# Attention output transposed and divided on TensorE, eight probability buffers, key stacks in long runs and a new order of work, on 8 cores of a Trainium2 chip

## The chip, the cores and the metric

The kernel runs on 8 cores of one Trainium2 chip. No core talks to another: each takes one of 4 sequences and half of its queries. A core has TensorE (PE, matmuls; PEld is its weight load), VectorE (DVE), ScalarE (ACT), GpSimd (POOL) and SyncE (SP, which here only issues DMAs). The metric is the device time of the slowest core in microseconds. One profiled execution gives the rows below.

## What is computed

Input x is (4, 1024, 256) in float32. The layer is a "macaron" block: half a feed-forward network, attention, half a feed-forward network.

```python
x = x + 0.5 * ffn(layernorm(x))      # 256 -> 1024, exact gelu, -> 256, with biases
x = x + attn(layernorm(x))
x = x + 0.5 * ffn(layernorm(x))      # the same weights again

def attn(x):                         # 16 heads, 16 columns a head
    q = concat(heads(x @ Wq_sem.T), rope(heads(x @ Wq_geo.T)))
    k = concat(heads(x @ Wk_sem.T), rope(heads(x @ Wk_geo.T)))
    scores = where(causal, q k^T / 4, -big)
    return concat_heads(softmax(scores) @ heads(x @ Wv.T)) @ Wo.T
```

## The kernel before

**Tiles.** A core holds all 1024 tokens of its sequence (8 tiles of 128), computes the first feed-forward network, keys and values for all of them, and queries, attention and the second feed-forward network for its 512 own rows. Tokens go in two chunks of 512 (`t`, `c` = 0, 1). Matmuls of the networks and projections run three times on high and low halves (`mm3`, L749). The feed-forward network has `up f m` (a 128x512 piece of the hidden layer, gelu on ACT, a high copy on ACT, the low part on DVE) and `down f a half` (24 matmuls of 256 columns for one tile of 128 tokens in its two halves). `stats e`, `norm e` and `transpose e` are the layernorm of a pair of tiles (DVE sums, POOL power, DVE scale, PE transposes, ACT high copy, DVE low part).

**Attention.** Queries and keys are each split into three bf16 parts, stored to DRAM (`parts t i`) and loaded back as stacks `k_st` and `q_st` of 96 rows (`load_keys`, `load_queries`), with 8 rows of masks below (`mask_rows`, from POOL's DMA queue) and 3 rows that carry the negated maxima. In 8 stages (chunk `c`, group of four heads) the kernel first computes scores with queries on the partitions only for their row maxima (`maxima s k`: PE L867 and L871, DVE reduce L714 or L716), splits the maxima into three bf16 parts on POOL (`split_max`), turns them on PE (`max_rows`), copies them on ACT and writes them as rows with a DMA. Then `scores u` (PE L895, L898) computes the scores with keys on the partitions, ACT takes the exponential (L599) into one of four buffers `probs`, and `sums u` (L914) multiplies by values and ones: the output transposed, with its denominators, in `pv_ps`. Four heads fill 128 partitions: of each 32, 16 hold the output and 16 the denominator.

**The end of attention.** ACT copies a stage's result to `o_sb`, SP stores it to `o_d` and loads numerators and denominators back in another layout (`gather`, L400), DVE takes a reciprocal of 128x256 elements (L725), and POOL (first chunk) or DVE (second) multiplies and splits. Four `project a` steps follow, then layernorm and the second feed-forward network (`f` = 2, 3).

**What sets the order.** `ORDER_TEXT` is one list of steps, written out. Each engine and SP walk the same list and do their own part of each step, in that order and with no step overtaking another on its engine; semaphores join them. Steps that need a PSUM bank of `ring` take turns through three banks in the order of the list: turn n waits until the reader of turn n-3 is done. The first maxima step waits for the mask rows to have landed:

```python
                if idx == 0:
                    pe.wait_ge(rows_loaded, 16 * (1 + NCH))
                    pe.wait_ge(consts, 10)
```

Of the kernel before, what the change touches and what calls it, by code (L numbers as in the profile page):

```python
# [26 lines left out]
P = 128  # L27
# [31 lines left out]
GELU_RING, PROBS_RING = 3, 4  # L59
# [23 lines left out]
def max_items(c):  # L83
# [29 lines left out]
    stats 0-1, norm 0-1, weight 0, transpose 0-1, weight 1-4, up 0 0-2, half_bias, weight 5, stats 2, up 0 3-5,  # L113
    norm 2, up 0 6-7, down 0 0 0, base 0, stats 3, transpose 2, down 0 0 1, weight 6, down 0 1 0, weight 7,
    down 0 1 1, down 0 2 0-1, stats 4, norm 3, weight 8, norm 4, base 1, down 0 3 0, mask_rows, transpose 3,
    down 0 3 1, stats 5, transpose 4, norm 5, up 1 0-2, base 2, transpose 5, up 1 3-4, qkv 0 0, parts 0 0, constants,
    qkv 0 1, up 1 5-7, down 1 0 0, qkv 0 2, parts 0 1-2, qkv 0 3, down 1 0 1, down 1 1 0-1, down 1 2 0-1, parts 0 3,
# [10 lines left out]
    split_max 6, sums 13, maxima 5 8-9, scores 16, maxima 5 10, scores 17, maxima 5 11-12, sums 14-15, maxima 5 13,
    scores 18-19, maxima 6 0-2, own_rows 1, sums 16-18, max_rows 5, maxima 6 3-4, gather 1, scores 20, maxima 6 5,
    scores 21, maxima 6 6-7, sums 19, maxima 6 8, scores 22-23, maxima 6 9-11, scores 24, maxima 6 12, sums 20-23,  # L130
    maxima 6 13, scores 25, gather 2, maxima 7 0-1, scores 26, maxima 7 2, sums 24, scores 27, maxima 7 3-4,
    max_rows 6, scores 28, maxima 7 5, scores 29, attention 0 0, maxima 7 6-8, scores 30, sums 25-29, maxima 7 9,
    split_max 7, gather 3, maxima 7 10, scores 31-32, maxima 7 11-12, scores 33, maxima 7 13, sums 30-31,
    scores 34-35, sums 32-33, max_rows 7, scores 36-37, sums 34-35, attention 0 1, gather 4, scores 38, sums 36-37,
    scores 39-40, project 0, scores 41, sums 38-39, gather 5-6, scores 42, project 1, stats 8, scores 43, sums 40-41,
    scores 44-45, sums 42-43, norm 8, scores 46, transpose 8, scores 47, sums 44-45, base 8, sums 46-47, up 2 0,
    attention 1 0, up 2 1-5, attention 1 1, up 2 6-7, down 2 0 0, project 2-3, stats 9, down 2 0 1, down 2 1 0,
    norm 9, transpose 9, gather 7, store 0, down 2 1 1, up 3 0-7, down 3 0 0-1, down 3 1 0, store 1, down 3 1 1,
    base 9
# [34 lines left out]
def macaron(nc, x, w1t, w2t, wqkt, wvt, wot, b1, b2, cos, sin, q_rows, k_rows, out):  # L174
    with ExitStack() as ctx:
# [8 lines left out]
        o_d = nc.dram_tensor("o_d", (len(STAGES), P, QH), F32).ap()  # L184
# [19 lines left out]
        n_part = sb("n_part", [P, 2, NPART, GH * 2], BF16)  # L204
        n_row = sb("n_row", [NPART * GH * 2, HG, P], BF16)
# [9 lines left out]
        probs = [behind_h[:, n // 2, GH * (n % 2):GH * (n % 2 + 1), QH:CH] for n in range(PROBS_RING)]  # L215
# [3 lines left out]
        k_st = sb("k_st", [P, H, S], BF16)  # L219
# [208 lines left out]
        def _(pool):  # L428
# [577 lines left out]
```

## Time and profile before

| | us |
|---|---|
| median of 3 runs (slowest core) | 191.5 |
| the three runs | 193.04, 191.5, 191.0 |
| span of the profiled execution, slowest core (2) | 190.2 |
| spans of all cores in it | 185.5 to 190.2 |

The profiled execution has no time of its own beside its span: the runs shown are timed apart, and their median stands 1.3 us above the span, which holds what lies around it as well. All rows are of core 2 unless they say otherwise. An idle time in brackets stands before the row's instruction, with what ended it; "issue" there is a wait for which the profile shows no engine.

### The profile page before, as it was taken

The numbers are of one execution on the slowest core, as the hardware profiler recorded it, in microseconds if no ns is written. First come the engines' busy times: TensorE is split into PE (matmuls) and PEld (weight loads), VectorE is DVE, ScalarE is ACT, GpSimd is POOL, SyncE is SP. The second block draws the span as 40 slices with busy tenths as digits, with TensorE's granted clock in tenths as the row PEclk, the third lists the DMA queues.
The fourth block names the chain that finished last, engine by engine and source line by source line (L and its number), as shares of the span: only waits on it lengthen the run. The fifth ranks groups of instructions, "written<-read, shape, count | busy, mean of one in ns | idle before, by whom it ended". The sixth has DMA issues, their size and how long they took to land.

```text
span 190.2 us, 3880 instructions; the slowest of 8 cores (185.5 to 190.2 us)
## 1 busy us (share of the span) xinstructions
PE 166.1 (87%) x1512; PEld 131.7 (69%) x1512; DVE 125.2 (66%) x238; ACT 99.1 (52%) x175; POOL 54.7 (29%) x104
## 2 busy tenths in 40 slices
PE   0489959999999998788999469999999999968993
PEld 0377859987899986565667236656666768967993
DVE  2744783877866465888999545999996046775340
ACT  3458853048584123233766325665869888641840
POOL 1304758962273620251520100010433131004000
PEclk9999996999999999969999957999999999999999
DMA  5996710067022349983478911000100111000101
GB/s 159 185 283 190 273 41 3 0 72 36 3 83 85 103 127 130 176 215 89 118 130 147 153 35 34 15 20 25 60 28 33 29 59 55 31 0 0 55 3 55
DMA packets 15690, 15.87 MB, mean 83 GB/s; under 512 B 1928, under 2 KB 14600, under 8 KB 15672
## 3 DMA queue, kind: packets, MB, share of 16 engines
q1 hardware_dynamic: 14712, 15.13, 32.4%
q0 software_dynamic: 816, 0.49, 3.6%
q8 instruction: 12, 0.20, 0.4%
q14 instruction: 6, 0.05, 0.1%
q10 hardware_dynamic: 144, 0.00, 0.0%
HBM read 12.13 MB, written 3.93 MB: 84 GB/s over the span
## 4 chain that ended last, share of the span: by engine, by line
PE 65%; DVE 10%; ACT 6%; DMA 6%; issue 4%; SPq 4%; POOL 3%; ACTq 0%; DVEq 0%; POOLq 0%
PE ring L749 18%; PE bank L749 12%; PE pv_ps L914 10%; PE bank L895 9%; PE ring L867 9%; DMA hb<-in_b 6%; SPq L407 2%; PE bank L898 2%; ACT g L558 2%; SPq L339 2%; DVE nmax L714 1%; PE ring L871 1%; POOL w L438 1%; DVE xn L643 1%; DVE res L690 1%
## 5 line engine op out<-in xcount | busy, mean ns | idle before, releaser
L599 ACT ACTIVATE behind_h<-bank 128x1024 f32<-128x1024 f32 (+3 forms) x48 | 37.7, 809 | 20.1 <-PE bank L898 14.3
L716 DVE TENSOR_REDUCE pmax<-ring 128x1 f32<-128x512 f32 (+1 forms) x56 | 35.3, 684 | 8.3 <-PE ring L867 6.4
L749 PE MATMUL ring<-xt,w 128*128 128x512 f32 (+1 forms) x192 | 37.2, 352 | 1.5 <-DVE xt L656 1.5
L749 PEld LDWEIGHTS ring<-xt,w 128*128 128x128 f32 x192 | 30.6, 196 | 7.0 <-issue 1.9
L867 PE MATMUL ring<-k_st,q_st 104*128 104x512 bf16 (+1 forms) x96 | 29.4, 358 | 6.3 <-issue 4.1
L661 DVE TENSOR_TENSOR h<-g,h 128x512 fp32r<-128x512 f32 (+1 forms) x32 | 19.2, 612 | 15.2 <-ACT h L548 15.2
L895 PE MATMUL bank<-q_st,k_st 107*128 107x256 bf16 (+3 forms) x192 | 27.1, 251 | 0.0
L749 PE MATMUL bank<-w,h 128*128 128x256 f32 x192 | 25.6, 293 | 0.0
L749 PEld LDWEIGHTS bank<-w,h 128*128 128x128 f32 x192 | 24.8, 199 | 0.5 <-DVE h L661 0.2
L558 ACT ACTIVATE g<-ring,b_sb 128x512 f32<-128x512 f32 (+1 forms) x32 | 18.5, 579 | 6.2 <-PE ring L749 5.1
L895 PEld LDWEIGHTS bank<-q_st,k_st 107*128 107x128 bf16 x192 | 17.4, 100 | 5.9 <-ACT behind_h L599 1.1
L914 PE MATMUL pv_ps<-behind_h,va 128*32 128x256 f32 (+3 forms) x384 | 20.6, 340 | 0.3 <-ACT behind_h L599 0.3
L867 PEld LDWEIGHTS ring<-k_st,q_st 104*128 104x128 bf16 x96 | 9.0, 99 | 14.4 <-issue 6.1
L898 PE MATMUL bank<-mask_t_bf,ident_bf 128*128 128x64 bf16 x128 | 16.6, 197 | 0.0
L548 ACT ACTIVATE h<-g 128x512 fp32r<-128x512 f32 (+1 forms) x32 | 16.2, 518 | 0.0
L914 PEld LDWEIGHTS pv_ps<-behind_h,va 128*32 128x32 f32 x384 | 10.4, 112 | 8.1 <-issue 3.2
L714 DVE TENSOR_REDUCE nmax<-ring 128x1 f32<-128x512 f32 (+1 forms) x24 | 15.1, 683 | 0.3
L485 POOL CAST n_part<-nmax 128x8 bf16<-128x8 f32 x8 | 1.5, 191 | 41.8 <-DVE nmax L719 34.9
L871 PE MATMUL ring<-mask_bf,ident_bf 128*128 128x128 bf16 x64 | 13.4, 221 | 0.0
L643 DVE TENSOR_SCALAR xn<-x,mv,rstd 128x256 f32<-128x256 f32 x20 | 9.8, 531 | 5.3 <-POOL rstd L433 5.3
L749 PE MATMUL ring<-w,h 128*128 128x256 f32 x96 | 12.3, 281 | 0.6 <-DVE x L677 0.6
L898 PEld LDWEIGHTS bank<-mask_t_bf,ident_bf 128*128 128x128 bf16 x128 | 11.8, 100 | 0.9 <-issue 0.3
(85 smaller groups left out, 209.0 us busy)
## 6 DMA issues: line engine op xcount, KB each, us to landing
k_parts_d<-k_parts SPq DMA_DIRECT2D x4, 384.0 KB, 2.6
q_st<-q_parts_d SPq DMA_DIRECT2D x12, 96.0 KB, 3.4
k_st<-k_parts_d SPq DMA_DIRECT2D x2, 576.0 KB, 7.6
x<-in_x SPq DMA_DIRECT2D x4, 256.0 KB, 6.3
stage<-in_w1t SPq DMA_DIRECT2D x4, 256.0 KB, 5.6
stage<-in_w2t SPq DMA_DIRECT2D x2, 512.0 KB, 9.7
o_d<-o_sb SPq DMA_DIRECT2D x8, 128.0 KB, 1.7
q_parts_d<-q_parts SPq DMA_DIRECT2D x4, 192.0 KB, 2.5
```

The source lines that it names most:

```text
L548: nc.scalar.activation(h[:, 0, m, ffn_cols(f)], g[:, (MT * f + m) % GELU_RING, 0:CH if f < 2 else QH], ACT.Copy).then_inc(h_hi, 1)
L558: nc.scalar.activation(g[:, (MT * f + m) % GELU_RING, 0:CH if f < 2 else QH], hid_ps(f, m), ACT.Gelu, bias=b1_sb[:, m:m + 1]).then_inc(gel ...
L599: nc.scalar.activation(probs[u % PROBS_RING][:, :, 0:w], st_ps[u % 2][:, :, 0:w], ACT.Exp, scale=SCALE).then_inc(exp_done, 1)
L661: nc.vector.tensor_tensor(h[:, 1, m, ffn_cols(f)], g[:, (MT * f + m) % GELU_RING, 0:CH if f < 2 else QH], h[:, 0, m, ffn_cols(f)].bitcast( ...
L714: nc.vector.tensor_reduce(nmax[:, s, hs, i], src, axis=AX.X, op=ALU.max, negate=True).then_inc(max_done, 1)
L716: nc.vector.tensor_reduce(pmax[:, grp, hs, i - 2, piece], src, axis=AX.X, op=ALU.max).then_inc(max_done, 1)
L749: done = nc.tensor.matmul(out, w(pw), acts(pa), start=first and n == 0, stop=last and n == len(PASSES) - 1)
L867: last = nc.tensor.matmul(dst, q_st[0:ROWS_S, c, GH * grp + hd, P * (i % 2):P * (i % 2 + 1)], k_st[0:ROWS_S, GH * grp + hd, k0:k0 + w], st ...
L871: last = nc.tensor.matmul(own, ident_bf[:], mask_bf[:].rearrange("p (b c) -> p b c", c=BLK), start=False, stop=True)
L895: last = nc.tensor.matmul(st_ps[u % 2][:, n, 0:w], k_st[0:ROWS_M, GH * grp + n, P * j:P * (j + 1)], q_st[0:ROWS_M, c, GH * grp + n, q0:QH] ...
L898: last = nc.tensor.matmul(st_ps[u % 2][:, n, 0:BLK], ident_bf[:], mask_t_bf[:, j % 2], start=False, stop=True)
L914: last = nc.tensor.matmul(pv_ps[VW * n:VW * (n + 1), s % 2, q0:QH], va[:, j, GH * grp + n, :], probs[u % PROBS_RING][:, n, 0:w], start=j = ...
```

## The change

It does six things.

1. The output no longer goes through DRAM. `divide s` turns a stage's `o_sb` on PE (two transposes of 128x128), DVE takes the reciprocal of 128x8 denominators and multiplies 128x2x64 elements out of PSUM into `heads_q`. `attention c k` turns `heads_q` back (two transposes), ACT makes the high copy and DVE the low part. Both take turns in `ring`. `o_d`, its 8 stores and 16 loads, the four large reciprocals and POOL's part are gone.
2. `PROBS_RING` is 8 instead of 4. The four new buffers share memory with the hidden layer's columns for the second network, whose first high copy now waits for all sums.
3. `n_part` is 128 columns wide, cleared once, so `max_rows` loads 128 columns instead of 24. `n_row` has 2 buffers instead of 4.
4. `k_st` is laid out as chunk, head, key: a load of keys has one run of 4 KB or 12 KB a row where it had runs of 1 KB. The mask rows become four DMAs instead of three.
5. The output is stored in four DMAs instead of two, and the bias `hb2` is loaded ahead of the last two token tiles.
6. `ORDER_TEXT` is rewritten throughout.

```diff
-GELU_RING, PROBS_RING = 3, 4
+GELU_RING, PROBS_RING = 3, 8
...
-    down 1 3 0, stats 6, down 1 3 1, base 3, load_keys 0 0, stats 7, load_queries 0 0-1, norm 6, values 0 0, norm 7,
-    values 0 1, transpose 6-7, load_keys 0 1, maxima 0 0-1, qkv 1 0, parts 1 0, maxima 0 2, qkv 1 1, values 1 0,
...
+    qkv 0 3, down 1 0 1, down 1 1 0, parts 0 3, down 1 1 1, stats 6, down 1 2 0, load_keys 0 0, down 1 2 1,
+    down 1 3 0, norm 6, load_queries 0 0, down 1 3 1, mask_rows, stats 7, transpose 6, values 0 0,
+    load_keys 0 1, values 0 1, norm 7, maxima 0 0, load_queries 0 1, transpose 7, maxima 0 1-2, qkv 1 0,
+    parts 1 0, qkv 1 1-2, values 1 0, maxima 0 3-4, parts 1 1-2, maxima 0 5, qkv 1 3, values 1 1, maxima 1 0,
...
-        n_part = sb("n_part", [P, 2, NPART, GH * 2], BF16)
-        n_row = sb("n_row", [NPART * GH * 2, HG, P], BF16)
+        n_part = sb("n_part", [P, 2, P], BF16)
+        n_row = sb("n_row", [NPART * GH * 2, 2, P], BF16)
...
-        k_st = sb("k_st", [P, H, S], BF16)
+        k_st = sb("k_st", [P, NCH, H, CH], BF16)
...
-                    src = k_parts_d[t].rearrange("n (r h) q -> (n r) h q", h=H)[0:DH * len(kp), GH * g0:GH * g1]
-                    sp.dma_start(k_st[rows, GH * g0:GH * g1, CH * t:CH * (t + 1)], src).then_inc(keys_loaded[t][n], 16)
+                    src = k_parts_d[t].rearrange("n (r h) q -> (n r) (h q)", h=H)[0:DH * len(kp), GH * CH * g0:GH * CH * g1]
+                    sp.dma_start(k_st[rows, t, GH * g0:GH * g1, :].rearrange("p h q -> p (h q)"), src).then_inc(keys_loaded[t][n], 16)
...
                 for c in range(NCH):
+                    nc.gpsimd.dma_start(k_st[ROWS:ROWS_M, c], k_src[:, c].unsqueeze(1).broadcast_to([ROWS_M - ROWS, H, CH])
+                                        ).then_inc(rows_loaded, 16)
...
+            def divide(s):
+                c, grp = STAGES[s]
...
+                dve.wait_ge(o_turned, s + 1)
+                nc.vector.reciprocal(rden[:, s % 2], o_ps(s)[:, :, :, DH]).then_inc(rden_ready, 1)
+                dve.wait_ge(rden_ready, s + 1)
+                place = heads_q[:, :, GH * DH * grp:GH * DH * (grp + 1)].rearrange("p a (h d) -> p a h d", d=DH)
+                nc.vector.tensor_tensor(place, o_ps(s)[:, :, :, 0:DH], rden[:, s % 2].unsqueeze(3).broadcast_to([P, QH // P, GH, DH]),
+                                        ALU.mult).then_inc(divided, 1)
...
             def attention(c, k):
...
+                n, cols = KT * c + k, slice(QH * c, QH * (c + 1))
                 dve.wait_ge(att_hi, n + 1)
+                nc.vector.tensor_tensor(att[:, 1, k, cols], att_ps(c, k), att[:, 0, k, cols].bitcast(F32), ALU.subtract).then_inc(att_lo, 1)
...
-                    pe.wait_ge(rows_loaded, 16 * (1 + NCH))
+                    pe.wait_ge(rows_loaded, 16 * 2 * NCH)
...
+            def divide(s):
+
+                pe.wait_ge(o_ready, s + 1)
+                bank_free("divide", s)
+                for a in range(QH // P):
+                    last = nc.tensor.transpose(o_ps(s)[:, a].rearrange("p h w -> p (h w)"), o_sb[:, s % 2, P * a:P * (a + 1)], ident[:])
+                last.then_inc(o_turned, 1)
```

On POOL, between the first and the second chunk of the first network. The rows of before, where `mask_rows` stands after the base of the second pair of tiles (`rstd` is `norm`, `x<-x,hb` is `base`, `k_parts` and `q_parts` are `parts 0 i`):

```order
L450 TENSOR_TENSOR x<-x,hb 128x256
L515 DMA k_st<-in_k_rows 11x16x1024 [waits w_lo,w1_lo]
L519 DMA q_st<-in_q_rows 8x16x256 x2
L431 TENSOR_SCALAR rstd<-mv 128x2 [waits mean_ready]
```

And POOL of the change, where the same DMAs are issued:

```order
L458 TENSOR_TENSOR k_parts<-res,k_parts 128x512 [waits part1] x2
L458 TENSOR_TENSOR q_parts<-res,q_parts 128x256 [waits part1] x2
L425 TENSOR_SCALAR rstd<-mv 128x2 [waits mean_ready]
L427 TENSOR_TENSOR rstd<-rstd,neg_half 128x2 [waits ve_ready]
L506 DMA k_st<-in_k_rows 11x16x512 [waits w_lo,w1_lo]
L508 DMA q_st<-in_q_rows 8x16x256
L506 DMA k_st<-in_k_rows 11x16x512
L508 DMA q_st<-in_q_rows 8x16x256
L425 TENSOR_SCALAR rstd<-mv 128x2 [waits mean_ready]
```

The mask rows have moved from behind `norm 4` to behind `norm 6`, past all of POOL's part of `parts 0`.

On PE, at the end of the first network, before (`bank<-w,h` is `down 1`, `wv` is `values 0`, `xn` is `transpose`, `k_st,q_st` is `maxima`):

```order
L749 MATMUL bank<-w,h 128x256 x23
L749 MATMUL ring<-wv,xt 128x256 [waits gelu_done,w_lo,xt_lo]
L749 MATMUL ring<-wv,xt 128x256 x11
L749 MATMUL ring<-wv,xt 128x256 [waits res_ready]
L749 MATMUL ring<-wv,xt 128x256 x11
L790 MATMUL ring<-ident,xn 128x128 [waits rope_step,xn_ready]
L790 MATMUL ring<-ident,xn 128x128 x3
L790 MATMUL ring<-ident,xn 128x128 [waits v_evac,xn_ready]
L790 MATMUL ring<-ident,xn 128x128 x3
L867 MATMUL ring<-k_st,q_st 128x256 [waits consts,rows_loaded,v_evac,queries_loaded0_0,keys_loaded0_0]
```

and in the change:

```order
L745 MATMUL bank<-w,h 128x256 x23
L790 MATMUL ring<-ident,xn 128x128 [waits gelu_done,xn_ready]
L790 MATMUL ring<-ident,xn 128x128 x3
L745 MATMUL ring<-wv,xt 128x256 [waits gelu_done,w_lo,xt_lo]
L745 MATMUL ring<-wv,xt 128x256 x11
L745 MATMUL ring<-wv,xt 128x256 [waits rope_step]
L745 MATMUL ring<-wv,xt 128x256 x11
L867 MATMUL ring<-k_st,q_st 128x256 [waits consts,rows_loaded,xt_lo,queries_loaded0_0,keys_loaded0_0]
L871 MATMUL ring<-mask_bf,ident_bf 128x2x64
L867 MATMUL ring<-k_st,q_st 128x256
L871 MATMUL ring<-mask_bf,ident_bf 128x2x64
L790 MATMUL ring<-ident,xn 128x128 [waits v_evac,xn_ready]
```

The first maxima step, with its wait for the mask rows, now stands ahead of `transpose 7` instead of behind it.

On SP, the loads of the second chunk's keys and queries for groups 1 to 3, before:

```order
L382 DMA q_st<-n_row 3x8x128 [waits n_row_ready]
L371 DMA q_st<-q_parts_d 16x3072 [waits w_lo,parts_stored3,parts_stored2]
L371 DMA q_st<-q_parts_d 16x3072 x5
L389 DMA o_d<-o_sb 128x256 [waits o_ready]
L382 DMA q_st<-n_row 3x8x128 [waits n_row_ready]
L358 DMA k_st<-k_parts_d 48x12x512 [waits w_lo,parts_stored1,parts_stored0]
L358 DMA k_st<-k_parts_d 32x12x512
L358 DMA k_st<-k_parts_d 16x12x512
```

and in the change:

```order
L394 DMA q_st<-n_row 3x8x128 [waits n_row_ready]
L383 DMA q_st<-q_parts_d 16x3072 [waits w_lo,parts_stored3,parts_stored2]
L383 DMA q_st<-q_parts_d 16x3072 x5
L394 DMA q_st<-n_row 3x8x128 [waits n_row_ready]
L370 DMA k_st<-k_parts_d 48x6144 [waits w_lo,parts_stored1,parts_stored0]
L370 DMA k_st<-k_parts_d 32x6144
L370 DMA k_st<-k_parts_d 16x6144
```

The keys keep their place behind two rows of maxima; the store of the output between them is gone.

## Rows read from the trace of the kernel before

**Rows 1.** The page's head: busy time, then the clock in 40 slices.
```profile
PE 166.1 (87%) x1512; PEld 131.7 (69%) x1512; DVE 125.2 (66%) x238; ACT 99.1 (52%) x175; POOL 54.7 (29%) x104
PEclk9999996999999999969999957999999999999999
```

**Rows 2.** Spans and mean granted clock of two cores.
```profile
core 2: 190.2 us, clock 0.964
core 4: 185.5 us, clock 0.982
```

**Rows 3.** The longest waits of PE: total, times, longest in us.
```profile
PE bank L790 <- DVE xn L643: 8.5, 2, 6.4
PE ring L867 <- issue: 4.1, 1, 4.1
PE ring L749 <- DVE att L732: 2.1, 1, 2.1
```

**Rows 4.** PE's timeline, 22 to 30 us: start, length in us, the work.
```profile
26.85 0.66 PE L790 MATMUL bank<-ident,xn 128*128 128x128 f32 x4 [2.03 <-DVE xn L643]
```

**Rows 5.** POOL's timeline, 14 to 26 us.
```profile
20.14 1.01 POOL L443 TENSOR_SCALAR hb<-hb 128x256 f32<-128x256 f32 x1 [3.68 <-DMA hb<-in_b]
```

**Rows 6.** The mask rows: POOL's timeline, then the DMA view (median to landing).
```profile
37.74 0.88 POOL L515 DMA_DIRECT2D k_st<-in_k_rows  x1
38.62 1.19 POOL L519 DMA_DIRECT2D q_st<-in_q_rows  x2
...
q_st<-in_q_rows POOLq DMA_DIRECT2D x2, 64.0 KB, 9.0
```

**Rows 7.** PE's timeline, 57 to 74 us.
```profile
57.12 10.45 PE L749 MATMUL bank<-w,h 128*128 128x256 f32 x84
67.41 3.04 PE L749 MATMUL ring<-wv,xt 128*128 128x256 f32 x24
71.40 0.66 PE L790 MATMUL ring<-ident,xn 128*128 128x128 f32 x4 [0.52 <-DVE xn L643]
73.56 1.63 PE L749 MATMUL ring<-xt,wqk 128*128 128x512 f32 x6 [0.70 <-DVE xt L656]
```

**Rows 8.** From down's end to the normed power: DVE's and POOL's timelines.
```profile
67.61 0.76 DVE L677 SCALAR_TENSOR_TENSOR x<-bank,x 128x256 f32<-128x256 f32 x2 [3.55 <-PE bank L749]
...
69.84 0.73 POOL L433 TENSOR_TENSOR rstd<-rstd,neg_half 128x2 f32<-128x2 f32 x1
```

**Rows 9.** SP's timeline, 60 to 106 us: its loads of stacks.
```profile
72.78 1.41 SPq L358 DMA_DIRECT2D k_st<-k_parts_d  x3
...
99.18 1.44 SPq L358 DMA_DIRECT2D k_st<-k_parts_d  x3
```

**Rows 10.** Key loads of 70 to 90 and of 95 to 112 us: landing, min/median/max.
```profile
DMA to landing us min/median/max: 3.1/5.9/10.1
DMA to landing us min/median/max: 7.5/9.4/10.6
```

**Rows 11.** Windows: busy time of each engine, then PEclk, DMA share, GB/s.
```profile
70.00:75.00 5.00, 3.78 (x26) 2.71 (x24) 3.32 (x7) 1.68 (x3) 0.57 (x1) 1.00 0.79 130
106.00:115.00 9.00, 4.91 (x52) 2.77 (x48) 3.38 (x6) 2.09 (x4) 0.78 (x4) 0.72 0.44 75
```

**Rows 12.** DVE's timeline, 86 to 112 us.
```profile
86.82 11.55 DVE L714 TENSOR_REDUCE nmax<-ring 128x2 f32<-128x512 f32 x18
98.41 8.81 DVE L716 TENSOR_REDUCE pmax<-ring 128x1 f32<-128x512 f32 x14
```

**Rows 13.** The chain of waits: four transposes on PE, and units of sums.
```profile
37.58 0.44 PE bank L790 x4
153.25 1.00 PE pv_ps L914 x16
```

**Rows 14.** The end of attention: DVE and PE, 165 to 176 us.
```profile
165.07 1.75 DVE L725 RECIPROCAL den<-den 128x256 f32<-128x256 f32 x1
168.24 1.69 PE L749 MATMUL ring<-wo,att 128*128 128x256 f32 x12 [2.11 <-DVE att L732]
```

More of the change, by code:

```diff
@@ L112 @@
 ORDER_TEXT = """
[L113 to L117, printed above, removed]
@@ L128 @@
[L128 to L132, printed above, removed]
@@ L133 @@
[L133 to L137, printed above, removed]
@@ new lines @@
+    split_max 0, max_rows 0, maxima 1 1, parts 1 3, maxima 1 2, load_keys 1 0, load_queries 1 0, maxima 1 3-5,
+    maxima 2 0-1, scores 0, maxima 2 2-3, split_max 1, max_rows 1, maxima 2 4, scores 1, maxima 2 5, scores 2,
+    maxima 3 0-1, scores 3, maxima 3 2, sums 0, maxima 3 3, sums 1, load_queries 1 1, max_rows 2, maxima 3 4,
+    scores 4, maxima 3 5, scores 5, split_max 2, maxima 4 0, sums 2-3, split_max 3, maxima 4 1-2, scores 6-7,
+    divide 0, maxima 4 3, sums 4, maxima 4 4, load_keys 1 1, scores 8, maxima 4 5-6, sums 5-7, maxima 4 7,
@@ new lines @@
+    scores 9, maxima 4 8-9, sums 8, maxima 4 10, max_rows 3, divide 1, scores 10, maxima 4 11-13, scores 11,
+    sums 9-10, split_max 4, maxima 5 0, sums 11, maxima 5 1, scores 12, divide 2, max_rows 4, maxima 5 2,
+    scores 13, maxima 5 3-4, attention 0 0, sums 12, maxima 5 5-6, scores 14, maxima 5 7, scores 15,
+    maxima 5 8, sums 13-14, scores 16, maxima 5 9-10, sums 15, scores 17, maxima 5 11, split_max 5,
+    maxima 5 12, scores 18, own_rows 0-1, maxima 5 13, maxima 6 0, sums 16-17, scores 19, maxima 6 1,
@@ new lines @@
+    scores 20, maxima 6 2, divide 3, max_rows 5, sums 18-19, maxima 6 3, scores 21, maxima 6 4, scores 22,
+    maxima 6 5-6, scores 23, maxima 6 7, scores 24, maxima 6 8, scores 25, maxima 6 9, sums 20-23, maxima 6 10,
+    scores 26, maxima 6 11-12, scores 27, maxima 6 13, sums 24, maxima 7 0, attention 0 1, scores 28,
+    maxima 7 1, sums 25-26, maxima 7 2, max_rows 6, scores 29, maxima 7 3, scores 30, maxima 7 4-6, sums 27-28,
+    split_max 6, maxima 7 7, scores 31, maxima 7 8, scores 32, divide 4, maxima 7 9, sums 29-31, maxima 7 10,
@@ new lines @@
+    scores 33, maxima 7 11, scores 34, maxima 7 12-13, sums 32, divide 5, scores 35, split_max 7, project 0,
+    scores 36, project 1, max_rows 7, scores 37, stats 8, attention 1 0, scores 38, sums 33-36, norm 8,
+    scores 39, store 0, scores 40, sums 37-39, scores 41-42, sums 40, transpose 8, divide 6, scores 43-44,
+    sums 41-42, scores 45, sums 43, scores 46-47, up 2 0-1, sums 44-47, up 2 2, base 8, divide 7, up 2 3-4,
+    attention 1 1, up 2 5-6, project 2-3, stats 9, up 2 7, norm 9, down 2 0 0-1, down 2 1 0, transpose 9,
@@ L140 @@
+    store 1, down 2 1 1, up 3 0-1, base 9, up 3 2-6, store 2, up 3 7, down 3 0 0-1, store 3, down 3 1 0-1
 """
@@ L166, in takes_turn @@
         return which[0] >= 2 and which[2] == 0
-    return name in ("up", "qkv", "values", "maxima", "max_rows", "project") or (name == "transpose" and which[0] >= 6)
+    return name in ("up", "qkv", "values", "maxima", "max_rows", "divide", "attention", "project") or (name == "transpose" and which[0] >= 6)
 TURNS = [step for step in ORDER if takes_turn(*step)]
@@ L770, in bank_free @@
                     pe.wait_ge(x2_ready, which[0] + 1)
+                elif name == "divide":
+                    pe.wait_ge(divided, which[0] + 1)
+                elif name == "attention":
+                    pe.wait_ge(att_lo, KT * which[0] + which[1] + 1)
                 elif name == "transpose":
@@ L928, in _ @@
             does = dict(transpose=transpose, up=up, down=down, qkv=qkv, values=values, maxima=maxima, max_rows=max_rows, scores=scores,
-                        sums=sums, project=project)
+                        sums=sums, divide=divide, attention=attention, project=project)
             for name, *which in ORDER:
```

137 lines of the change are left out of this document (59 added, 78 removed).

## The prediction, as it was put on record

> **What bounds the kernel now.** I read the page's head first: PE is busy for 166.1 of 190.2 us and no other engine for more than 131.7, so PE's order of work sets the end, and the gain to be had is its 24 us of idle time and its slow clock [rows 1]. Then the cores: core 4 ends 4.7 us before core 2 with a clock of 0.982 against 0.964 [rows 2], so part of the slowest core's time is clock. Then PE's waits [rows 3]: the start (6.4), the end of a DMA that no engine stands for (4.1), the last attention chain (2.1). Last the timelines around these, for what comes late. Between them one stretch is bound by DVE: from 86.8 to 107 us it reduces maxima back to back, 18 in 11.55 and 14 in 8.81 us, 0.64 each [rows 12].
>
> **The sum**, against the profiled span of 190.2 us. The runs' median stands 1.3 us above it, and I add that at the end.
>
> *The early bias.* PE idles for 2.03 us ahead of `transpose 2` [rows 4]. Behind that wait stands POOL's chain: it sat 3.68 us until the bias landed and scaled it only at 20.14 [rows 5]; the weight's low part and `norm 2` are queued behind. In the change the bias is loaded ahead of the last 512 KB of tokens, and `norm 2` is ready while PE still multiplies. The idle 2.0 goes. The clock shows 6 tenths in the slice from 28.5 to 33.3 us, behind this gap [rows 1]: 4.75 us at some 0.65 lose 1.4 to 1.7 us, of which I take 1.4 back. **-3.4**. Late next would be the low parts of the hidden layer on DVE, which PE takes one by one, so nothing more.
>
> *The mask rows.* This is the step that decides. In the kernel before their three DMAs are issued at 37.7 us and nobody waits: the first starts at 37.74, the last at about 39.2, and it lands 9.0 later, so all are there 10.5 us after the first issue [rows 6]. They are needed at 72 us. In the change POOL reaches them only behind `parts 0 3` and `norm 6`. Call E the end of `down 1 1 1` on PE: 48 matmuls of `down` follow it, 84 take 10.3 us, so E is 67.6 - 5.9 = 61.7 [rows 7]. From the end of a `down` to the end of `norm` the rows show 67.57 to 70.57, 3.0 us [rows 8]. So the first mask DMA is issued at E + 3.0, and if the four land like the three did, all are there at E + 13.5. PE reaches `maxima 0 0` after those 48 matmuls (5.9), one `transpose` (0.44, [rows 13]) and `values 0` (2.9, [rows 7]): E + 9.25. It waits at least 4.25 us, and behind it in PE's queue stand `transpose 7`, all projections of chunk 1, and so their stores, loads and stages 4 to 7. Before, `transpose 7` came first and nothing was late. The bounds: below, 4.25 us (or none, rival 1); above, the mask rows share the DMA engines with the stack loads that SP issues at the same time, and those last until their last key load has landed, 73.7 + 10.1 = 83.8 = E + 22.1 [rows 9, 10], a wait of 12.9. The engines are busy 0.79 of the time in 70 to 75 us already [rows 11]. I take 5.5, nearer to the row of the mask rows themselves, since most of their data moves before SP's large loads begin. After such a gap PE runs slow, as behind the one at 106.75 [rows 11]; it is partly waiting there anyway, so I add 1.0. **+6.5**.
>
> *Projections of chunk 1.* Between `qkv 1 0` and the rope of `qkv 1 1` stood a maxima step (0.64 on DVE [rows 12]); now none. One ACT copy is no longer behind `values` either. **-0.8**.
>
> *Divides in the DVE-bound stretch.* Two of the eight come before `maxima 5 0`. No row shows them. A reciprocal of 256 columns takes 1.75 us [rows 14]; 8 columns of it are worth 0.05, and with the multiplication of 128 columns the pair costs at least two short instructions, some 0.3; above, 1.75. The nearest row is a reduction of 512 columns from PSUM, 0.64 [rows 12]; I take 0.55 each. **+1.1**.
>
> *The wait for keys.* PE idles 4.1 us at 106.75 before `maxima 5 0` [rows 3]. SP issued the keys of chunk 1, groups 1 to 3, at 99.18 [rows 9], and the last of the three DMAs took 10.6 us to land [rows 10]. In the change the store of the output ahead of them is gone, so they are issued some 0.9 us earlier relative to DVE's maxima, while PE arrives 1.1 later. The wait is 4.1 - 2.0 = 2.1 if they land as slowly, and 0 if they land in 7.5 like the first [rows 10]; with runs of 12 KB I take 0.8. **-3.3**. Clock behind it: 0.72 over 9 us in 106 to 115 us [rows 11] loses 2.5; a wait of 0.8 should not bring it down. **-2.5**.
>
> *PE's own work from there to the last sums.* Added: divides 2 to 6 and three `attention` steps, 16 transposes, at 0.11 (four take 0.44 [rows 13]), 1.8. Taken off: two units of sums now stand ahead of `maxima 5 0`, in DVE's stretch, at 0.5 each (16 matmuls, two units, in 1.00 [rows 13]). **+0.8**.
>
> *The end.* Before, the last output goes to DRAM and back, waits for 1.75 us of reciprocal [rows 14], and PE idles 2.1 us ahead of `project 2` [rows 3]; for a further wait behind it I take 0.6, the size of those in [rows 7]. Now the chain is two turns on PE, two short DVE instructions and two copies. DVE has it behind a low part, so I leave 0.3 of waiting, and 4 transposes cost 0.5: 2.7 - 0.8 = **-1.9**.
>
> *At nothing:* eight probability buffers (no wait for an exponential is among the long ones of [rows 3]); 128 columns of `n_part` (a load on PE runs beside matmuls); the divides' banks (their readers are the same DVE that paces the maxima). If DVE fell behind, each divide would hold a bank of three and cost PE its own length.
>
> 190.2 - 3.4 + 6.5 - 0.8 + 1.1 - 3.3 - 2.5 + 0.8 - 1.9 = 186.7 us of span, **188.0 us** by the runs, 1.8% less than 191.5.
>
> **Rivals.**
>
> 1. *No wait for the mask rows.* They land by E + 9.25: less than 6.3 us after their first issue, where 10.5 were seen [rows 6]. For it: the runs on the key side are now half as long and four DMAs could spread better. Against: the same bytes to the same 11 partitions, beside other traffic. Time: 188.0 - 6.5 = 181.5.
>
> 2. *The mask rows starve: slower than before.* The place is `maxima 0 0`, the price the whole upper bound: they finish only when SP's key and query loads have drained, a wait of 12.9, 7.4 more than forecast: 195.4, slower by 2%. It decides against the change from a wait of 9.0 us on (191.5), and by over 1% from 10.9. For it: the DMA share is 0.79 in 70 to 75 us without the mask rows [rows 11], and the key loads' runs grow to 12 KB while POOL's stay at 1 KB. Against: the loads of group 0 are short, and the large ones are issued some 7 us after E, when the mask rows have been moving for 3. The Trainium skill, "DMA: Bandwidth & Descriptors", section "Queues, rings and completion order", says that a DMA engine serves the queues that have work in turn and takes a whole packet from one before it goes to the next. By that rule alone SP's longer runs would each hold up POOL's short ones, which is this rival; no row of this kernel has both queues busy at once, so the trace neither bears it out nor speaks against it.
>
> 3. *The order costs elsewhere.* The new interleaving of scores, sums and divides makes PE wait for banks or exponentials in the 43 us from 115 on, where it now waits for nothing. I see no such place, but 8 divides and 4 `attention` steps at 0.5 each would be 4 to 5 us: 192.5.
>
> **Chances.** Forecast (a wait of 3.5 to 8 us) 0.52; rival 1 0.15; rival 2 (a wait above 8) 0.25; rival 3 0.08. About 1% is what a measurement of this kernel can tell from no change: faster by over 1% is below 189.6, slower above 193.4. Faster: rival 1 and the two thirds of the forecast with a wait below 7.1, 0.50. Same: the rest of the forecast and the short end of rival 2, with half of rival 3, 0.30. Slower: 0.20. The range runs from 182.5, which leaves out most of rival 1, to 195, which leaves out the upper end of rival 2. The forecast's own range is 186 to 190.5.
>
> **What the profile after would show.** Right: PE waits 4 to 8 us at the maxima line (L867) near 70 us, and the wait ends with a DMA; `transpose 7` and the chunk's projections follow; no gap of 2 us before 27 us; at `maxima 5 0` a wait under 1.5 us and a granted clock of 1.00 behind it; `project 2` within 6 us of the last sums; DVE's reciprocals of 8 columns under 0.2 us. Wrong: no wait near 70 (rival 1), or one over 9 (rival 2), or new waits of PE for DVE or ACT from 115 on (rival 3). If the key loads still take over 10 us to land, their wait stays at 2 or more and brings the clock down with it.

## The result: 208.9 us, 9% slower

The changed kernel takes 208.9 us (median of six runs, 207.1 to 209.7), the kernel before 191.7 in the same comparison: a ratio of 1.088, interval 1.083 to 1.093. Forecast were 188.0 and a range of 182.5 to 195. Where executions fell into a slower state of the chip (one of these six, and two of the four of the first kernel of experiment 3, whose others took 198.0 and 200.0 us), the ratio leaves them out and the median does not. The profiled execution took 207.06, its slowest cores (0 and 6) 205.3 us. The head of its page, of core 6, to hold against [rows 1]:

```profile
PE 168.2 (82%) x1536; PEld 133.5 (65%) x1536; DVE 126.1 (61%) x250; ACT 98.7 (48%) x175; POOL 54.9 (27%) x102
PEclk9999888999999985556999999999999999999999
```

PE is busy 2 us longer and the span is 15 longer: what was lost is idle time, with four slices of low clock in the middle. The cores agree within 2.7 us, so it is no accident of one core. All further rows of this kernel are of core 0. PE's longest waits, total, times and longest, for [rows 3]:

```profile
PE ring L867 <- issue: 18.9, 2, 18.7
PE bank L790 <- DVE xn L634: 7.6, 1, 7.6
```

The wait of 4.1 for keys is gone from this list and that for `att` too. In their place stands one of 18.7 us, and PE's timeline (start, length) says where:

```profile
68.20 3.11 PE L745 MATMUL ring<-wv,xt 128*128 128x256 f32 x24
90.05 0.37 PE L867 MATMUL ring<-k_st,q_st 104*128 104x256 bf16 x1 [18.74 <-issue]
```

That is `maxima 0 0` behind `values 0`, the wait on the mask rows. It is 15.6 to 19.1 us on the eight cores. POOL's timeline of the same stretch shows the end of `norm 6` and the four mask row DMAs:

```profile
64.51 0.72 POOL L427 TENSOR_TENSOR rstd<-rstd,neg_half 128x2 f32<-128x2 f32 x1
70.11 0.88 POOL L506 DMA_DIRECT2D k_st<-in_k_rows  x1 [4.89 <-issue]
70.99 0.62 POOL L508 DMA_DIRECT2D q_st<-in_q_rows  x1
71.59 0.61 POOL L506 DMA_DIRECT2D k_st<-in_k_rows  x1
72.17 0.62 POOL L508 DMA_DIRECT2D q_st<-in_q_rows  x1
```

Two things are off at once. POOL is done with `norm 6` at 65.2, but starts the first DMA 4.9 us later, for no reason that the profile names. And from there the last DMA lands only at 89.9 (issued at 72.17, landing 17.7 us later), 19.7 us after the first issue: the DMA view gives the medians to landing, where [rows 6] had 9.0.

```profile
k_st<-in_k_rows POOLq DMA_DIRECT2D x2, 176.0 KB, 16.0
q_st<-in_q_rows POOLq DMA_DIRECT2D x2, 64.0 KB, 17.2
```

What they met is in SP's timeline: the loads of group 0 from 63.1 us on, and from 68.9 the large ones of groups 1 to 3.

```profile
63.11 1.33 SPq L370 DMA_DIRECT2D k_st<-k_parts_d  x3
66.13 2.62 SPq L383 DMA_DIRECT2D q_st<-q_parts_d  x6
68.86 2.27 SPq L370 DMA_DIRECT2D k_st<-k_parts_d  x3
```

The DMA view of 84 to 89 us, by then with SP's queue (q1) all but empty:

```profile
q0 software_dynamic: 577, 0.24, 113.0%
q1 hardware_dynamic: 11, 0.00, 3.6%
```

Half of the mask rows' 0.49 MB was moved only then (a share can pass 100%, as it adds up the times of packets). And no packet of POOL's queue (q0) moved before 76.6 us, 6.5 us after the first issue; on the eight cores it is 3.8 to 7.7 us, where it was 1.5 in the kernel before. So the rows first stood still while SP's loads were moved, the large ones issued from 68.9 us on, then shared the engines with them, and then moved the rest alone.

Behind the gap the clock is low, as [rows 11] had shown. Windows: busy times of PE, PEld, DVE, ACT and POOL, then clock, DMA share, GB/s.

```profile
80.00:90.00 10.00, 0.00 (x0) 0.00 (x0) 0.00 (x0) 0.00 (x0) 0.00 (x0) 0.50 1.12 89
90.00:108.00 18.00, 14.59 (x78) 11.53 (x79) 11.76 (x21) 5.50 (x12) 3.88 (x8) 0.77 0.17 55
```

### The profile page after: what moved, and what is told of

Its sections match the earlier page's. It is cut to its first block, busy times and chain, and to the rows that moved or that the text cites. A ratio compares the mean times of both kernels' runs of the same rounds, so it can differ in the third digit from the quotient of the medians.

```text
span 205.3 us, 3929 instructions; the slowest of 8 cores (202.6 to 205.3 us)
## 1 busy us (share of the span) xinstructions
PE 168.2 (82%) x1536; PEld 133.5 (65%) x1536; DVE 126.1 (61%) x250; ACT 98.7 (48%) x175; POOL 54.9 (27%) x102
## 4 chain that ended last, share of the span: by engine, by line
PE 52%; DVE 15%; issue 12%; DMA 9%; ACT 7%; SPq 4%; POOL 0%; ACTq 0%; DVEq 0%
PE ring L745 15%; PE pv_ps L913 9%; PE bank L894 8%; PE ring L867 8%; DMA x<-in_x 5%; PE bank L745 5%; DVE nmax L705 3%; DVE h L652 3%; DVE res L681 2%; ACT h L539 2%; DMA q_st<-q_parts_d 2%; PE bank L897 2%; ACT g L549 2%; SPq L351 1%; PE ring L871 1%
## 5 line engine op out<-in xcount | busy, mean ns | idle before, releaser
L867 PE MATMUL ring<-k_st,q_st 104*128 104x512 bf16 (+1 forms) x96 | 30.2, 355 | 23.2 <-issue 19.1
L745 PE MATMUL ring<-xt,w 128*128 128x512 f32 (+1 forms) x192 | 39.7, 362 | 1.5 <-DVE xt L647 1.5
L707 DVE TENSOR_REDUCE pmax<-ring 128x1 f32<-128x512 f32 (+1 forms) x56 | 36.4, 686 | 3.3 <-PE ring L867 1.6
L745 PEld LDWEIGHTS ring<-xt,w 128*128 128x128 f32 x192 | 31.8, 201 | 6.9 <-DVE w L641 1.9
L652 DVE TENSOR_TENSOR h<-g,h 128x512 fp32r<-128x512 f32 (+1 forms) x32 | 20.9, 672 | 14.2 <-ACT h L539 14.0
L894 PE MATMUL bank<-q_st,k_st 107*128 107x256 bf16 (+3 forms) x192 | 26.4, 246 | 0.0
L549 ACT ACTIVATE g<-ring,b_sb 128x512 f32<-128x512 f32 (+1 forms) x32 | 18.5, 581 | 13.5 <-PE ring L745 11.4
L894 PEld LDWEIGHTS bank<-q_st,k_st 107*128 107x128 bf16 x192 | 17.2, 98 | 4.9 <-ACT behind_h L590 1.1
L531 ACT ACTIVATE xt<-ring 128x512 fp32r<-128x512 f32 x4 | 2.4, 599 | 30.3 <-PE ring L790 30.3
L634 DVE TENSOR_SCALAR xn<-x,mv,rstd 128x256 f32<-128x256 f32 x20 | 11.5, 617 | 7.7 <-POOL rstd L427 7.7
L539 ACT ACTIVATE h<-g 128x512 fp32r<-128x512 f32 (+1 forms) x32 | 16.1, 518 | 0.0
L897 PE MATMUL bank<-mask_t_bf,ident_bf 128*128 128x64 bf16 x128 | 15.9, 193 | 0.0
L624 DVE BATCH_NORM_STATS2 stats<-x 128x6 f32<-128x256 f32 x20 | 7.5, 417 | 10.3 <-DMA x<-in_x 10.1
```

What stands on the lines that cost most here:

```text
L539: nc.scalar.activation(h[:, 0, m, ffn_cols(f)], g[:, (MT * f + m) % GELU_RING, 0:CH if f < 2 else QH], ACT.Copy).then_inc(h_hi, 1)
L549: nc.scalar.activation(g[:, (MT * f + m) % GELU_RING, 0:CH if f < 2 else QH], hid_ps(f, m), ACT.Gelu, bias=b1_sb[:, m:m + 1]).then_inc(gel ...
L652: nc.vector.tensor_tensor(h[:, 1, m, ffn_cols(f)], g[:, (MT * f + m) % GELU_RING, 0:CH if f < 2 else QH], h[:, 0, m, ffn_cols(f)].bitcast( ...
L707: nc.vector.tensor_reduce(pmax[:, grp, hs, i - 2, piece], src, axis=AX.X, op=ALU.max).then_inc(max_done, 1)
L745: done = nc.tensor.matmul(out, w(pw), acts(pa), start=first and n == 0, stop=last and n == len(PASSES) - 1)
L867: last = nc.tensor.matmul(dst, q_st[0:ROWS_S, c, GH * grp + hd, P * (i % 2):P * (i % 2 + 1)], k_st[0:ROWS_S, k0 // CH, GH * grp + hd, k0 % ...
```

## Where the time lies, stage by stage

To compare kernels whose cores differ by 3 us, I read six marks of PE's timeline on each of the eight cores and took the median: the end of the last `down` of the first network, the first matmul of `maxima 0 0`, `2 0`, `5 0` and `6 0`, and the end of the last `sums`; then the span. Each column is the time from the mark before, in us. "Rows early" and "old front" are experiments that follow; the row of old front is of its second measurement.

| kernel | first network | to maxima 0 0 | to 2 0 | to 5 0 | to 6 0 | to last sums | to the end | span |
|---|---|---|---|---|---|---|---|---|
| before | 65.9 | 4.6 | 17.5 | 20.4 | 12.0 | 35.7 | 31.7 | 187.9 |
| after | 68.4 | 20.9 | 20.1 | 19.1 | 9.6 | 39.2 | 27.3 | 204.5 |
| rows early | 69.5 | 3.6 | 18.1 | 19.6 | 9.5 | 39.2 | 27.2 | 186.8 |
| old front | 65.9 | 4.6 | 17.8 | 19.7 | 9.6 | 39.2 | 27.2 | 184.0 |

(The medians are of marks, so a row adds up within 0.3 only.)

## Experiments

**1. The mask rows alone.** One step of the order is moved back, once in the changed kernel, and once, the other way, in the kernel before:

```diff
-    ... constants, weight 8, transpose 4 ... down 1 3 1, mask_rows, stats 7
+    ... constants, weight 8, mask_rows, transpose 4 ... down 1 3 1, stats 7
```
```diff
-    base 1, down 0 3 0, mask_rows, transpose 3 ... norm 6, values 0 0
+    base 1, down 0 3 0, transpose 3 ... norm 6, mask_rows, values 0 0
```

> The changed kernel with one step moved back: mask_rows stands behind weight 8, early in the second chunk of the first network, instead of behind norm 6. Theory A, the wait for the mask rows and the slow clock behind it are the whole loss: the wait of 18.7 us goes, and of the clock (0.76 and 0.83 in the 20 us behind the wait) about 3.4 us come back: 208.9 - 22.1 = 186.8, range 184 to 189. Rival B, the rest of the new order costs as well: over 191.7, some 195.

> The kernel before with one step moved: mask_rows stands behind norm 6. Theory A (the move alone makes the loss): norm 6 ends at about 70.6 us, the DMAs land 10.5 to 18 us later, PE would be at the maxima at 72.1 us, so it waits 9 to 17 us and runs at a slow clock behind it: 203 to 213 us. Rival C (the long runs of the key loads make most of the wait): the keys of this kernel are loaded in runs of 1 KB, so the rows land 10.5 us after the first issue as they do alone, a wait of 9: about 202. Rival B: the move costs little here, under 196.

Rows early: **190.9 us**, ratio 0.997 (0.993 to 1.001). The kernel before with late rows: **201.9 us**, ratio 1.055 (1.049 to 1.061). So the place of this one step costs 18 us in the changed kernel (208.9 - 190.9) and 10.4 in the kernel before. It is the whole of the loss; but rows early gives no gain either, which theory A's 186.8 had expected. The kernel before with late rows stays just below the 203 to 213 of its theory A, and so does PE's wait, 8.9 us on the slowest core (3) and 7.2 to 10.9 on the eight, where 9 to 17 were expected:

```profile
PE ring L867 <- DMA q_st<-q_parts_d: 8.9, 1, 8.9
```

On this core the last to land is the queries of group 0 (80.2 us, the mask rows 79.5): the mask rows delay SP's loads too, not only the other way round. In this kernel POOL has no pause ahead of the DMA (65.30 behind a `norm 6` that ends at 65.34), so that pause belongs to the changed kernel.

**2. Which part of the wait is the fight for the DMA engines, and whether long runs are to blame.** In one kernel the key stack gets its old layout, with runs of 1 KB; in the other SP holds the large load of keys until the rows are in.

```diff
-        k_st = sb("k_st", [P, NCH, H, CH], BF16)
+        k_st = sb("k_st", [P, H, NCH, CH], BF16)[:].rearrange("p h c q -> p c h q")
...
-                    src = k_parts_d[t].rearrange("n (r h) q -> (n r) (h q)", h=H)[0:DH * len(kp), GH * CH * g0:GH * CH * g1]
+                    src = k_parts_d[t].rearrange("n (r h) q -> (n r) h q", h=H)[0:DH * len(kp), GH * g0:GH * g1]
```
```diff
                 sp.wait_ge(w_lo, WO)
+                if (t, n) == (0, 1):
+                    sp.wait_ge(rows_loaded, 16 * 2 * NCH)
```

> The changed kernel with the key stack in the old layout, so that each load of keys has runs of 1 KB instead of 4 or 12 KB; mask_rows stays late. Theory C (a DMA engine takes one packet from each queue in turn, so long packets of SP's queue hold up POOL's short ones): the rows land in at most 13 us instead of 18, and the wait falls from 18.7 to 10 to 13 us: about 202. Rival D (the bytes of both queues add up, whatever the length of the runs): the wait stays at 17 to 20, 208 to 211.

> The changed kernel with SP holding the large key load (keys 0 1, and the queries behind it) until all mask rows have landed. Theory T1 (the two queues fight for the DMA engines): alone the rows land 10.5 us after their first issue, as in the kernel before, so at 70.1 + 10.5 = 80.6 us; the wait falls from 18.7 to 9.3: 199 to 201 us, with the keys landing before they are needed. Rival T2 (POOL's queue is slow at this place on its own account): the wait stays at 15 to 19 and the keys come late as well, 209 or more.

Short runs: **209.4 us** (1.096, 1.091 to 1.100), as slow as the changed kernel. PE's wait is 17.7 on the slowest core, and 17.7 is the median over the cores in both kernels. Held loads: **199.8 us** (1.046, 1.042 to 1.050), 9.1 less than the changed kernel, and the rows land as fast as they do alone, 10.1 us from the first issue to the last landing. The DMA view with short runs:

```profile
k_st<-in_k_rows POOLq DMA_DIRECT2D x2, 176.0 KB, 13.5
q_st<-in_q_rows POOLq DMA_DIRECT2D x2, 64.0 KB, 15.4
```

and with held loads, with PE's wait and POOL's first DMA of that kernel:

```profile
k_st<-in_k_rows POOLq DMA_DIRECT2D x2, 176.0 KB, 7.0
q_st<-in_q_rows POOLq DMA_DIRECT2D x2, 64.0 KB, 7.4
```
```profile
PE ring L869 <- issue: 8.3, 1, 8.3
```
```profile
71.59 0.88 POOL L508 DMA_DIRECT2D k_st<-in_k_rows  x1 [4.09 <-issue]
```

So the fight with the large loads costs some 9 us: theory T1 holds. It does not hang on the length of SP's runs: theory C falls, and the time and the wait are those of rival D. SP's queue in the DMA view of 62 to 92 us (packets, MB, share), in the changed kernel and with short runs:

```profile
q1 hardware_dynamic: 1072, 2.56, 54.7%
```
```profile
q1 hardware_dynamic: 2416, 2.56, 52.1%
```

The Trainium skill ("DMA: Bandwidth & Descriptors", section "Queues, rings and completion order") says that an engine drains a whole packet, typically of some 9 to 17 descriptors, from one queue before it switches. The packets that the profile counts were less than half as long with short runs, and the rows gained nothing; whether they are the packets of that rule, no run here shows. The 4.1 us pause of POOL stays when the large loads are held, so it isn't their doing.

**3. How late is too late.** The rows are issued directly behind `parts 0 3`, ahead of `norm 6`; then the same with SP's hold.

```diff
-    parts 0 3, down 1 1 1, stats 6 ... down 1 3 1, mask_rows, stats 7
+    parts 0 3, mask_rows, down 1 1 1, stats 6 ... down 1 3 1, stats 7
```

> The changed kernel with mask_rows directly behind parts 0 3 on POOL, ahead of norm 6, so at 62.6 us on POOL instead of 65.2. Theory W (POOL's first DMA there stands 4.9 us because of something that belongs to the later place): no gap here, the rows are issued at 62.6 and land 10.5 to 15 us later, at 73 to 78; PE is there at 71.3 and waits 2 to 7 us: 192 to 197. Rival X (the gap comes with the DMA step wherever it stands late): issued at 67, landing at 80 to 85, 200 to 204.

> The same, and SP holds keys 0 1 until the mask rows have landed. If the queues' fight is the rest of the wait, the rows land 8 to 10.5 us after their issue, at 71 to 73, and PE waits at most 2 us: 190 to 193. If the wait comes from POOL's queue alone, as in e9_rows_mid.

**200.9 us** (1.040, 1.029 to 1.051) and **197.2 us** (1.031, 1.024 to 1.037), both slower than expected. The 200.9 lies in rival X's range, but not for its reason: POOL's pause is gone, on every core, as theory W has it, and what missed is W's landing time (16.1 to 17.5 us from the first issue to the last landing on cores 4 to 7, not 10.5 to 15). In the second kernel the last additions of `parts 0 3` and the DMA read

```profile
63.45 0.67 POOL L460 TENSOR_TENSOR q_parts<-res,q_parts 128x256 bf16<-128x256 f32 x1 [2.60 <-ACT q_parts L577]
64.10 0.88 POOL L508 DMA_DIRECT2D k_st<-in_k_rows  x1
```

But even with the large loads held, the rows needed 10.0 and 12.1 us to land (medians), 16.5 from the first issue to the last landing, and PE still waited 8.0:

```profile
PE ring L869 <- DMA q_st<-q_parts_d: 8.0, 1, 8.0
```

Now the rows run beside SP's loads of group 0 (issued from 64.6 us on), and each slows the other: the queries of group 0 take 7.9 us to land (median) instead of 2.7 in the changed kernel, and the last of them and of the rows land within 0.2 us of each other. My 2 us had counted the large loads as the only traffic.

**4. Why rows early gains nothing.** By the table, rows early is 3.6 us better than the kernel before from `maxima 0 0` on (113.7 against 117.3 us) and 1.0 on the way there, and 3.6 worse in the first network. So the order of the kernel before is taken up to `maxima 0 0`, and the new one from there; everything else is as changed.

> The changed kernel with the order of the kernel before up to the first maxima step (early mask rows, both transposes of pair 6-7 and all three stack loads of the first chunk ahead of maxima 0 0), and the new order from there. Theory F (the new front of the order costs time, the rest gains): the median core reaches the maxima at 73.1 us in the changed kernel with early rows and at 70.5 in the kernel before, and from there to the end takes 113.7 against 117.3: so 191.5 - 3.6 = 187.9, with transpose 7 out of the second part 187.5; range 186.5 to 188.5. Rival G (what the new order gains behind the maxima hangs on its front): 190 to 191.5, as with early rows alone.

**188.0 us** (0.986, 0.979 to 0.993), just as theory F says. Measured once more:

> The kernel of e5_old_front again, to narrow its interval: 188.0, ratio 0.98 to 0.985 to the kernel before.

**187.5 us**, ratio 0.980 (0.974 to 0.986). This is the fastest version of the study and beats both kernels. PE's longest waits in it:

```profile
PE bank L789 <- DVE xn L633: 7.3, 2, 6.9
PE ring L866 <- DVE res L695: 2.1, 1, 2.1
PE ring L744 <- DVE xt L646: 1.5, 1, 1.5
PE ring L866 <- issue: 0.9, 2, 0.7
```

What is left is the start and the wait for the rope of chunk 1; the wait for keys is at 0.7.

**5. The new front.** Two tries at what makes it slow: the bias load back in its old place, and `weight 8` with the mask rows earlier (by 5.6 us on POOL of the slowest cores, not by the 12 that were written down), both on rows early.

```diff
-            sp.dma_start(hb2[:], b2.partition_broadcast(P)).then_inc(hb2_loaded, 16)
             for e in range(2, TILES // 2):
                 load_tokens(e)
+            sp.dma_start(hb2[:], b2.partition_broadcast(P)).then_inc(hb2_loaded, 16)
```
```diff
-    weight 6-7, down 0 3 0-1 ... constants, weight 8, transpose 4
+    weight 6-8, down 0 3 0, mask_rows, down 0 3 1 ... constants, transpose 4
```

> The changed kernel with early mask rows, and the load of the bias hb2 back behind the last two token tiles. Theory of the prediction (the early bias is worth 3.4 us): 190.9 + 3.4 = 194.3. Rival (the idle 2.0 us before transpose 2 stood on one core of the profiled execution alone, where seven others had 0.4 to 0.8): 190.9, at most 191.6.

> The changed kernel with weight 8 directly behind weight 7 and mask_rows behind down 0 3 0, some 12 us earlier than behind the old place of weight 8. With the rows behind weight 8 DVE's rope addition took 3.00 us instead of 0.56 while POOL worked off its delayed additions, and PE idled 1.6 us for it. Theory P (POOL's pile-up causes that): the 1.6 us go, 189.3, range 188.7 to 190. Rival: the pile-up meets other work of DVE, 190.5 to 191.5.

Bias late: **192.1 us** (1.003, 1.000 to 1.007) beside 0.997 (0.993 to 1.001) with the early load. The intervals just touch; a gain of 3.4 us is excluded, one of 1 us is not. The first network, where the gain was to be, takes 69.3 us with the late load and 69.5 with the early one (the mark of the table above). Rows earlier: **193.5 us** (1.014, 1.005 to 1.023), worse than either expectation. The trace says why. POOL:

```profile
36.98 2.40 POOL L432 TENSOR_TENSOR wqk<-stage,wqk 128x1024 fp32r<-128x1024 f32 x1
39.32 1.36 POOL L432 TENSOR_TENSOR wv<-stage,wv 128x512 fp32r<-128x512 f32 x1
...
45.73 0.72 POOL L427 TENSOR_TENSOR rstd<-rstd,neg_half 128x2 f32<-128x2 f32 x1
```

DVE beside it, and PE:

```profile
37.05 3.78 DVE L634 TENSOR_SCALAR xn<-x,mv,rstd 128x256 f32<-128x256 f32 x2 [0.56 <-POOL rstd L427]
...
46.48 0.99 DVE L634 TENSOR_SCALAR xn<-x,mv,rstd 128x256 f32<-128x256 f32 x2 [3.99 <-POOL rstd L427]
```
```profile
47.53 1.12 PE L790 MATMUL bank<-ident,xn 128*128 128x128 f32 x4 [2.64 <-DVE xn L634]
```

A pair of DVE's scalings takes 3.78 us instead of 0.73, until POOL's two weight additions are over; then `norm 5` stands on POOL behind the third addition and four DMAs, and PE waits 2.6 us for it. In rows early the same happens with the rope's addition:

```profile
51.02 2.83 POOL L444 TENSOR_TENSOR x<-x,hb 128x256 f32<-128x256 f32 x4
```
```profile
51.46 3.00 DVE L684 TENSOR_TENSOR rot<-rot,res 128x512 f32<-128x512 f32 x1
```
```profile
54.49 0.63 ACT L571 ACTIVATE k_parts<-rot 128x512 bf16<-128x512 f32 x1 [4.44 <-DVE rot L684]
55.03 0.67 ACT L549 ACTIVATE g<-ring,b_sb 128x512 f32<-128x512 f32 x1
```
```profile
55.75 1.67 PE L745 MATMUL ring<-xt,w 128*128 128x512 f32 x6 [1.58 <-ACT g L549]
```

DVE's 0.69 become 3.00, ACT waits for it with its copy and the gelu behind, and PE idles 1.58 for that gelu. So moving the rows cures one wait, and what POOL does for them makes the next.

**6. New code in the old order, and short runs on the fastest version.** All of the new code runs in the order of the kernel before, `divide s` put in behind each stage's sums; and the old-front kernel gets the short runs of experiment 2.

> All of the new code (transposes and division on TensorE, eight buffers, 128 columns of n_part, long runs, early bias, four stores) with the order of the kernel before, the divide steps put in behind each stage's sums. Theory O (the order makes the gain behind the maxima, the code alone adds 24 transposes): + 2.6 of transposes, + 1.3 of divides in DVE's stretch, - 2.7 for the last chain, - 0.9 for the store ahead of the key load: 191 to 193. Rival M (the code makes the gain): 187 to 189.

> The same with the key stack in the old layout (runs of 1 KB). Theory L (the long runs shorten the wait for the keys of chunk 1): in the late kernel they took it from 0.88 to 0.30 us, and the stage around it from 21.47 to 20.55, so 188.0 + 0.9 = 188.9. Rival (the run length changes nothing that PE waits for here): within 0.3 of 188.0.

Old order: **193.7 us** (1.014, 1.007 to 1.022), a little above 191 to 193. Short runs on the old front: **188.8 us** (0.986, 0.980 to 0.992) beside 187.5; the intervals overlap, the sign and size are theory L's, and on the median core PE idles 1.6 us in the stage up to `maxima 5 0` with short runs and 0.9 with long ones. So the new code alone costs 2 us, and the new order from `maxima 0 0` on gains 6 on it. The long runs may be worth about 1, which the overlapping intervals leave open.

## The prediction's steps against the runs

The forecast was 188.0 and the result 208.9. The term of the mask rows is short by 11.5 us of that (6.5 against 18.0, 208.9 - 190.9), all the other terms together by 9.4: they summed to -10.0, and rows early stands at -0.6.

*The mask rows, +6.5: the step that failed.* The mechanism, its place and its waiter were right; its size was wrong, and the true wait of 18.7 lies even above the upper bound of 12.9. In parts, on core 0: the issue came at E + 7.8 (70.1 with E = 62.3) instead of E + 3.0; the rows needed 19.7 us from the first issue to the last landing instead of 10.5; PE was there at E + 9.0, as computed: 7.8 + 19.7 - 9.0 is 18.5, and PE starts 0.2 later. The late issue, 4.8 us, is POOL's pause of 4.9, for which the prediction had no term; the other 9.2 are the transfer's. SP's large loads came at E + 6.6, as said, but now ahead of the rows and not 3 us behind them. Rival 2 named what happened, but its bound (the rows finish when "SP's key and query loads have drained") left out that half of the rows' bytes still had to be moved after SP's queue was empty, at the 47 GB/s of that stretch. The choice of 5.5 rested on "most of their data moves before SP's large loads begin", which no row showed. Rival 2 also weighed the length of runs, for which experiment 2 shows no effect, and had POOL's "stay at 1 KB"; those on the key side were halved from 2 KB (`11x16x1024` to `11x16x512`), as rival 1 has it. I gave rival 2 a chance of 0.25; with [rows 11] at 0.79 before any mask row was in flight, it deserved the larger one.

*The early bias, -3.4: the second step that failed.* The idle 2.03 us of [rows 4] is one core's. On the other cores of the same execution the wait at that place is 0.4 to 0.8 us. The core was the slowest by its clock and this gap, and a mend for what befell one core leaves the next slowest at 188.5. I read the cores for their clock only. Besides, the new front is slower by itself: the first network ends 2.4 us later than before on the median core.

*Projections of chunk 1, -0.8:* with the stage before it, 21.7 us in rows early against 22.1: -0.4.

*Divides in DVE's stretch, +1.1:* the pair takes 0.20 and 0.29, near the 0.55 taken. DVE's timeline:

```profile
127.06 0.21 DVE L719 RECIPROCAL rden<-ring 128x8 f32<-128x8 f32 x1
127.31 0.29 DVE L722 TENSOR_TENSOR heads_q<-ring,rden 128x128 f32<-128x128 f32 x1
```

Two of them stand ahead of `maxima 5 0`: 1.0.

*The wait for keys, -3.3, and the clock behind it, -2.5:* right in kind, the second too large. PE's idle time in the stage that ends at `maxima 5 0` fell from 3.6 to 0.8 us on the median core, -2.8. PE's row at `maxima 5 0` has a wait of 0.18:

```profile
129.33 0.38 PE L867 MATMUL ring<-k_st,q_st 104*128 104x512 bf16 x1 [0.18 <-issue]
```

The loads themselves still take 7.5 to 9.5 us on core 0, so the runs of 12 KB are at most a small part of it (experiment 6); they are issued earlier against DVE. The stage behind, to `6 0`, fell by 2.5, but 16 matmuls of `sums` and 4 of `scores` (1.5 by [rows 13] and their 0.11) have left it and two turns of two transposes have come (0.4): some 1.4 is clock.

*PE's own work, +0.8:* here the step that failed is a deduction. The 16 transposes cost what was computed (the stage to the last sums grew by 3.5, of which 1.7 are 12 matmuls of `up 2` taken from the end, 0.5 scores, and 1.3 twelve transposes). But the two units of sums that moved ahead of `maxima 5 0` weren't free in DVE's stretch: with 2.8 less idle time the stage is only 0.8 shorter in rows early. Without the deduction of 1.0 the term is +1.8.

*The end, -1.9:* 31.7 to 27.3, less the 1.7 moved: -2.7. `project 2` starts without any wait. Better than forecast.

*Rival 3* did not come: PE waits for nothing worth naming from 113 us on.

In sum the kernel from `maxima 0 0` on gained 3.6 us of the 6.6 added up for it and for the projections, or 4.6 against core 2, on whose gaps the sum was made.

## What stays open

Why POOL pauses 3.2 to 5.1 us ahead of its first DMA in three of the kernels (after, short runs, held loads; on all cores) isn't settled. In before, in before with late rows, in old front and in both kernels with the rows behind `parts 0 3` no core has one, and in rows early and rows earlier all have 0.7. On each core with the pause, two small transfers on the instruction queues run in it. They are also counted in the DMA view of 62 to 92 us:

```profile
q8 instruction: 1, 0.02, 0.3%
q14 instruction: 1, 0.01, 0.1%
```

By the packets' times, on 19 of the 24 cores the second of them ends within 1.3 us before the DMA starts, and on 5 behind that. That POOL waits for its own instructions behind SP's loads would fit; no run here tells it from something else that happens at that place.

Of the 3.6 us that the first network of rows early takes longer than that of the kernel before, the rope's addition explains 1.6. What makes the other 2, which the changed kernel has as well, isn't found; the bias load isn't it.

## What to carry to other kernels

A load that nobody waits for has a hidden price: how long it takes beside the traffic of its new place, not alone. Before moving one, add up the bytes of both queues up to the landing, and give the bound for the shared case the rest that is left when the other queue is empty. Ask also what is on its way when it is issued: the rows' first packet moved only 6.5 us after the issue, beside loads of another queue. And read a wait on all cores before booking its removal: the slowest core's private gap is not the kernel's.

## What the runs showed of the hardware

- Two queues to the same DMA engines hold each other up in both directions: the mask rows take 7.0 to 9.0 us to land alone (medians of the DMA view), 10.0 and 12.1 beside the loads of group 0 (held loads of experiment 3), and 16.0 and 17.2 beside the large ones (changed kernel); the queries of group 0 take 7.9 beside the rows and 2.7 without them.
- A transfer can stand still before its first packet moves: 6.5 us while SP's large loads were moved, 1.5 with SP's queue empty (held loads, and the kernel before).
- POOL's DMAs stay slow when alone: 0.24 MB in 5 us with the share of its queue at 113%.
- A DVE operation that starts beside POOL's additions out of memory ends after them: 3.78 us instead of 0.73, and 3.00 instead of 0.69. The Trainium skill ("SBUF — State Buffer", section "SBUF: two separate sides") says that DVE and GpSimd share one pair of ports, which is an exclusive lock for the whole instruction when the DVE operation has two inputs in SBUF or runs in a 2-port mode. These rows agree (the rope's addition has two such inputs), and they show DVE waiting out all four of POOL's additions, 51.02 to 53.85 us, and not one.
- The low clock followed the long gap here as in the kernel before: 0.50 in the gap's second half, and 0.77 over the 18 us behind it, in which the stage to `maxima 2 0` took 20.1 us instead of 18.1.
